# A mixture-of-experts layer: 320 + 256 slots per expert in place of 340 + 256, with the 64-row tile fetched as 128 rows

## The diff under test

The first half of `SHORT` becomes 320 slots. The tiles of an expert are then 128, 128, 64, 128 and 128 rows, and the short form holds 576 slots. A list `fetched` says how many rows are fetched for a tile: as many as it has, but 128 where it has 64. The index loads, the gather and the transposes of that tile go over 128 rows (its own 64 and the next 64 of the table, which belong to the tile behind it); ACT and DVE take the first 64 columns of each transpose out of PSUM. `down` and `scatter` of the tile have 64 rows. The threshold of `counts` is `SHORT.slots`, and so becomes 576. `WHOLE` has no tile of 64 rows and stays as it is.

```diff
         self.slots = sum(widths)
+        self.fetched = [P if r == P // 2 else r for _, r in self.tiles]
...
-SHORT = Cut((CAP // 2, 2 * P))
+SHORT = Cut((2 * P + P // 2, 2 * P))
...
-                        at, r = ex.cut.tiles[last]
+                        at, r = ex.cut.tiles[last][0], ex.cut.fetched[last]
                         sp.dma_start(dst[0:r, last, :], table[bass.ds(base + at, r), :]).then_inc(moved[s], 16)
...
-                    r = ex.cut.tiles[n][1]
+                    r = ex.cut.fetched[n]
                     settle(pool)
                     made(pool.indirect_dma_start(
...
-                    made(act.activation(xe_hi[:, :, o:o + r], ps[BANK[s]][:, 0:DT * r].rearrange("p (h t) -> p h t", h=DT),
+                    made(act.activation(xe_hi[:, :, o:o + r], ps[BANK[s]][:, 0:DT * width].rearrange("p (h t) -> p h t", h=DT)[:, :, 0:r],
                                         ACT.Copy), "act", s)
...
                     made(dve.tensor_tensor(xe_lo[:, :, o:o + r],
-                                           ps[BANK[s]][:, 0:DT * r].rearrange("p (h t) -> p h t", h=DT),
+                                           ps[BANK[s]][:, 0:DT * width].rearrange("p (h t) -> p h t", h=DT)[:, :, 0:r],
                                            xe_hi[:, :, o:o + r].bitcast(F32), ALU.subtract), "dve", s)
...
                 if kind == "xe_turn":
                     n = a[0]
-                    r = ex.cut.tiles[n][1]
+                    r = ex.cut.fetched[n]
                     wait(pe, "pool", ex, ("gather", n))
```

More of the change, by code:

```diff
@@ L980, in expert_step @@
                     o, r = ex.cut.tiles[n]
+                    width = ex.cut.fetched[n]
                     wait(act, "pe", ex, s)
```

## What the kernel has to compute

```python
cap = max(1, math.ceil(T * K * CAP_FACTOR / E))   # 2176 * 2 * 1.25 / 8 = 680
logits = jnp.clip(xf @ Wr, -CLAMP, CLAMP)          # xf: the 2176 normalized rows
top_v, top_i = jax.lax.top_k(logits, K)            # K = 2 of E = 8 experts
...
pos = jnp.sum(jnp.cumsum(oh.astype(jnp.int32), axis=0) * oh, axis=-1) - 1
xe = jnp.zeros((E, cap + 1, D), x.dtype).at[experts, pos_safe].set(xf[tokens])[:, :cap]
h = jax.nn.silu(jnp.einsum('ecd,edf->ecf', xe, W1)) * jnp.einsum('ecd,edf->ecf', xe, W3)
ye = jnp.einsum('ecf,efd->ecd', h, W2)             # D = 256, F = 1024
out = jnp.zeros((T, D), x.dtype).at[tokens].add(wk[:, None] * yp)
```

## Baseline

| | |
|---|---|
| median of 3 runs | 689.18 us (687.34 to 699.11) |
| the profiled execution | 687.07 us |
| its span, first to last instruction | 685.3 us |
| PE, weight loads (PEld) | 602.3 us (88%), 560.2 us (82%) busy |
| DVE, ACT, POOL | 374.7 us (55%), 330.4 us (48%), 347.7 us (51%) busy |
| the 1536 matmuls of `up` (L1628 on `xe_hi` and `xe_lo`) | 216.4 + 153.9 us busy |
| the 960 matmuls of `down` (L1670) | 117.4 + 89.8 us busy |

### One profiled run, no edit

The page is one execution under the profiler, slowest core; times in us unless marked ns, Lnnn a source line. Parts: engine busy times, 40 slices in busy tenths (PEclk is TensorE's granted clock), DMA queues, the critical chain, the costliest instruction groups (busy, mean ns, idle before and its releaser), DMA issues.

```text
span 685.3 us, 14471 instructions
## 1 busy us (share of the span) xinstructions
PE 602.3 (88%) x5058; PEld 560.2 (82%) x5058; DVE 374.7 (55%) x943; ACT 330.4 (48%) x870; POOL 347.7 (51%) x416
## 2 busy tenths in 40 slices
PE   4999999999879957840699999999999999999991
PEld 3998789689867845520599999999999999999991
DVE  4666665767846754871264563745637355473530
ACT  4496476638557721210263563626536264462520
POOL 5003311320366854014295785977859688596321
PEclk9999999999999977965699999999999999999997
DMA  8511030212201100101516235263342625322011
GB/s 271 199 63 65 21 111 2 64 50 82 64 2 33 36 2 2 39 28 48 173 60 181 55 120 97 59 181 62 127 82 60 188 54 168 41 95 32 8 17 24
DMA packets 49157, 52.49 MB, mean 77 GB/s; under 512 B 16576, under 2 KB 37616, under 8 KB 49104
## 3 DMA queue, kind: packets, MB, share of 16 engines
q1 hardware_dynamic: 39312, 40.94, 18.9%
q0 software_dynamic: 8704, 9.81, 8.2%
q10 hardware_dynamic: 1088, 1.05, 0.5%
HBM read 40.26 MB, written 11.51 MB: 76 GB/s over the span
## 4 chain that ended last, share of the span: by engine, by line
PE 73%; issue 10%; POOL 6%; DVE 4%; DMA 3%; ACT 3%; SPq 0%; POOLq 0%; DVEq 0%; ACTq 0%
PE ps L1628 42%; PE ps L1670 17%; POOL slot_table L932 3%; PE ps L1794 2%; PE ps L1835 2%; POOL sb_rounded L870 2%; PE ps L1740 2%; PE ps L1849 2%; PE ps L1830 1%; PE ps L1646 1%; DMA sb_tokw<-in_L_tok_weight 1%; DMA sb_att<-xn_rows,sb_g_index 1%; PE ps L1810 1%; PE ps L1842 1%; PE ps L1757 1%
## 5 line engine op out<-in xcount | busy, mean ns | idle before, releaser
L1628 PE MATMUL ps<-sb_xe_hi,sb_rounded 128*128 128x340 f32 (+1 forms) x1024 | 216.4, 303 | 0.3 <-issue 0.2
L1628 PEld LDWEIGHTS ps<-sb_xe_hi,sb_rounded 128*128 128x128 f32 x1024 | 169.7, 189 | 2.0 <-issue 1.1
L1628 PE MATMUL ps<-sb_xe_lo,sb_rounded 128*128 128x340 f32 (+1 forms) x512 | 153.9, 301 | 0.0
L1670 PE MATMUL ps<-sb_rounded,sb_h_hi 128*128 128x256 f32 (+1 forms) x640 | 117.4, 285 | 0.0
L1228 DVE TENSOR_TENSOR sb_dec<-ps,sb_gate 128x340 f32<-128x340 f32 (+1 forms) x128 | 60.0, 469 | 81.7 <-ACT sb_gate L992 78.8
L1628 PEld LDWEIGHTS ps<-sb_xe_lo,sb_rounded 128*128 128x128 f32 x512 | 96.8, 189 | 0.0
L1670 PEld LDWEIGHTS ps<-sb_rounded,sb_h_hi 128*128 128x128 f32 (+1 forms) x640 | 95.5, 181 | 0.0
L992 ACT ACTIVATE sb_gate<-ps 128x340 f32<-128x340 f32 (+1 forms) x128 | 53.2, 415 | 80.5 <-PE ps L1628 77.1
L1670 PE MATMUL ps<-sb_rounded,sb_h_lo 128*128 128x256 f32 (+1 forms) x320 | 89.8, 281 | 0.0
L1235 DVE TENSOR_TENSOR sb_h_lo<-sb_dec,sb_h_hi 128x340 fp32r<-128x340 f32 (+1 forms) x128 | 89.2, 696 | 0.2
L858 POOL DMA_INDIRECT out_rows<-sb_att,sb_s_index x40 | 62.8, 1570 | 51.7 <-DVE sb_att L1243 46.2
(11 more groups left out here) (183 smaller groups left out, 1064.9 us busy)
## 6 DMA issues: line engine op xcount, KB each, us to landing
sb_raw<-in_L_ffn_W SPq DMA_DIRECT2D x24, 512.0 KB, 5.6
sb_x_in<-in_x SPq DMA_DIRECT2D x16, 512.0 KB, 3.5
sb_x_in<-in_L_ffn_W SPq DMA_DIRECT2D x16, 512.0 KB
sb_h<-in_L_ffn_W SPq DMA_DIRECT2D x8, 512.0 KB, 3.9
out_rows<-sb_h SPq DMA_DIRECT2D x16, 128.0 KB, 1.7
xn_rows<-sb_xn SPq DMA_DIRECT2D x16, 128.0 KB, 1.7
xn_rows<-sb_kt SPq DMA_DIRECT2D x1, 1024.0 KB, 7.3
out_rows<-sb_kt SPq DMA_DIRECT2D x1, 1024.0 KB, 9.5
```

The lines of the kernel that those rows point to most:

```text
L1628: ins = pe.matmul(out_ap, lhs, rhs, start=(i == 0), stop=(i == n - 1))
L1670: ins = pe.matmul(ps[BANK[s]][0:r, 0:D], hh[:, f, o:o + r], w2s[:, f, ww, :], start=(f == 0 and i == 0), stop=(f == FT - 1 and i == 2))
```

## A guess before measuring

PE's unbroken matmul stream was taken as the bound. Terms -6.9 - 0.3 - 0.15 + 0.56 + 0.2 = -6.6 us took the profiled 687.07 to 680.5, forecast as 681 us, range 679.5 to 685.

## Timing with the edit

The edit saved 1.1% of the run time.

| | before | after |
|---|---|---|
| median of 6 runs | 688.74 us (687.34 to 699.11) | 682.0 us (679.44 to 689.88) |
| ratio, with 95% interval | | 0.989 (0.986 to 0.992) |
| the profiled execution, its span | 687.07, 685.3 us | 683.6, 681.9 us |
| PE, PEld busy | 602.3, 560.2 us | 599.3, 556.6 us |
| DVE, ACT, POOL busy | 374.7, 330.4, 347.7 us | 371.5, 328.7, 347.6 us |

The time fell by 1.1% (0.8 to 1.4); the medians lie 6.7 us apart, where 6.6 were forecast. The ratio leaves out the runs of 699.11 and 689.88 us, each over 1.5% above the fastest of its kernel.

What follows compares the result with a forecast made beforehand.

Steps and rivals of the forecast that it cites:

- The bound: Expert stage: PE's stream of matmuls runs without a break through eight experts, so shortening it shortens the kernel.
- The columns: In `up`, 96 of 192 matmuls per expert move 320 columns instead of 340: 9.0 ns each, 6.9 us gained.
- The bank wait at f = 1: PE's pause from f = 0 to f = 1 in `up`: Silu and product 40 ns shorter, 0.3 us gained over seven.
- The tile of 64 rows: In `down`, its weight load has 64 columns instead of 84: 0.15 us gained in eight experts.
- The transposes and gathers: Transposes of 128 rows instead of 84 cost 0.56 us on PE; 44 more gathered rows cost nothing on POOL.
- the gather ahead of the first expert: Before the first expert nothing covers the gather's landing: 44 more rows cost 0.2 us, bounds 0 and 0.5.
- POOL's slack: POOL's last `w2_split` ends 1.88 us before `down`; the shorter `up` takes 0.86, about 1.0 us is left, nothing lost.
- DVE and ACT "lose work": In the expert stage DVE and ACT, at half load, lose work; no cost was counted.
- a sign that it is wrong: Prediction is wrong if PE begins to wait for DVE within `up`; one of several such signs.
- The sum: Whole kernel: all terms give -6.6 us, smallest gain 5.0, largest 7.4.
- weight loads set the pace: Rival, in `up`: matmuls start when weights are in, fewer columns save nothing, 687.7 us; chance 0.06.
- The whole form: Rival: an expert exceeds 576 rows, so all experts run in `WHOLE`, half 1 with 340 columns, 740 us; chance 0.04.

Runs made afterwards that it cites:

- the two repeats: The changed kernel run again unaltered, twice: 681.46 us, ratio to before 0.990, and 683.46 us, ratio 0.992.
- the run with 256 + 256: Changed kernel with half 0 also cut to 256 slots, four tiles, rows past 512 of an expert left out, threshold still 576: 644.16 us.

## Review

### Why the prediction was right, step by step

- **The bound.** Right, and nearly too simple. I read from the earlier trace rows that PE's stream runs without a break. The distances of the starts said otherwise: a step from f to the next took 3.29 us in the eighth expert, which is PE's own pace, and 3.30 to 3.31 in the loop; the steps from f = 0 and from f = 1 were 0.1 us longer each in the loop than in the eighth expert (3.49 against 3.38, 3.39 against 3.29). The bank loop of half 0 was as long as PE's stream, and its pauses are too short for the table of waits. Together they are the 0.28 us between an `up` of 26.63 and one of 26.35.
- **The columns.** The size was exact: 146.7 ns measured, 147 forecast, and 25.75 us for `up` against 25.8. That it was paid out was in part luck, since it depended on a thing that I hadn't looked at: the 20 columns left half 0, which shortens both PE's stream and the loop. I would have costed them the same in half 1, and there they were worth next to nothing.
- **The bank wait at f = 1.** Forecast 0.45 us, measured 0.44. I named the right path (Silu 454 to 439 ns, product 512 to 492, 35 ns together against 40 forecast), but only for f = 1, and costed the cover of half 1 at nothing since no pause was seen. That step held by its outcome alone. What made the path long at f = 0 was not named either: it was in part the order of two waits.
- **The tile of 64 rows.** 0.15 us forecast, nothing found: 2.83 us against 2.82. The weight load fell from 151 to 135 ns and hides as before; the 0.04 us between 84 and 128 rows was the scatter of these pieces, which run from 2.82 to 2.88 us at 128 rows in the kernel before.
- **The transposes and gathers.** 0.56 us forecast for the transposes; some 0.3 measured for both together, within the scatter. POOL's issue of a gather takes 0.95 to 1.04 us as before, so 44 more rows are free there. The 0.2 us of the gather ahead of the first expert can't be seen, since the start of the experts moves by up to 7 us from run to run; on the chain, the wait for the last gather was 5.89 us against 6.80, not longer.
- **POOL's slack.** 1.0 us forecast, 0.92 measured in the same way, by the chain (0.76 by the first start of `down`); the last `w2_split` took 0.98 us here instead of 0.73. Nothing waits yet, as forecast, and the run with 256 + 256 shows what comes next.
- **DVE and ACT "lose work".** This is the step that failed. It is true of the sums and missed the phase: with a shorter f, DVE's subtraction of the first expert met three of POOL's in a row. The first expert was to gain 0.9 us and lost 0.3 (29.30 us against 29.01; in the two repeats 29.01 and 29.51). The pauses there grew from 0.33 to 1.51 us, which is about the difference. The prediction had named this as a sign that it is wrong, PE beginning to wait for DVE within `up`, and by that sign it was: once, for 1.10 us, in the first expert.
- **The sum.** In the middle of the run 0.85 us per expert, as forecast, and 1.0 in the last; with the first expert's loss 5.8 to 6.1 us in the stage of the experts, against 6.8 forecast there (6.6 and the 0.2 of the gather). The median fell by 6.7; what it has beyond the stage lies within what the start of the experts varies. So 6.7 against 6.6 is closer than the terms deserve, and in part luck.
- **The rivals.** That weight loads set the pace is refuted by the spacing of 146.7 ns, with PEld again busy for 25.55 of 25.75 us. The whole form was not taken, by no row to spare.

### What to carry to other kernels

Where two halves of a job take turns in their PSUM banks, work out two lengths for each step, PE's own matmuls of both halves and the loop of one half (its matmuls and its emptying), and shorten what lies in both: a saving in the other half may be worth nothing, and an engine that looks busy without a break hides pauses of some hundredths of a microsecond that only the distances of the starts show. A gain on the bounding engine also moves it against the others: look for the engines that it will now meet at a new phase (here DVE and POOL), and at the next slack (here 0.76 us) before more is cut. On an engine with several waits ahead of an instruction, try the one that is met last at the end: here it was worth 0.17 us per expert, in the loop and not behind it.

### What the runs showed of the hardware that was not expected

- The spacing of matmuls in `up` at full clock is 111.1, 117.8, 146.7 and 155.6 ns at 236, 256, 320 and 340 columns, and 124.2 at 272 in the attention. The columns divided by 2.4 GHz give 98.3, 106.7, 133.3, 141.7 and, for 272, 113.3 ns; the spacings are 11 to 14 ns above that at each of these widths, though the weight load beside each is shown with 188 ns.
- A DVE subtraction from SBUF waited 2.3 us for three consecutive POOL subtractions to end (2.76 us against 0.42).
- The order of two waits, of which one was long met: with the late one last, ACT's Silu at f = 0 began 0.08 us sooner and DVE's product another 0.1, worth 0.17 us per expert on PE. At other f, and in the expert behind the loop, no such delay was there.
- 64, 84 or 128 rows of a `down` tile cost the same 2.8 us, with 24 matmuls that move 256 columns each.
